# Gate and up projection of an expert over all 512 tokens, in a PSUM bank each, in an eight-core transformer kernel

**Profiler page.** The page is one execution under the profiler, slowest core; times in us unless marked ns, Lnnn a source line. Parts: engine busy times, 40 slices in busy tenths (PEclk is TensorE's granted clock), DMA queues, the critical chain, the costliest instruction groups (busy, mean ns, idle before and its releaser), DMA issues.

```text
span 422.1 us, 7568 instructions; the slowest of 8 cores (418.1 to 422.1 us)
## 1 busy us (share of the span) xinstructions
PE 407.0 (96%) x2712; PEld 235.3 (56%) x2712; DVE 322.4 (76%) x795; ACT 286.6 (68%) x594; POOL 104.5 (25%) x137
## 2 busy tenths in 40 slices
PE   9889999999999999999998999999999999999997
PEld 7773334333343445568654765694543554478976
DVE  3582899899789888888529988968888988475591
ACT  2349999899999997744584255625989888843240
POOL 8556530000000023161220343304000113244340
PEclk9999999999999999999999969999999999999999
DMA  5400000000000000410010004000100000300400
GB/s 132 154 1 3 0 2 0 2 2 2 2 0 2 0 2 2 103 47 2 2 23 9 2 1 149 2 2 9 21 0 2 0 2 15 137 2 26 151 0 26
DMA packets 9590, 10.94 MB, mean 26 GB/s; under 512 B 5529, under 2 KB 8249, under 8 KB 9426
## 3 DMA queue, kind: packets, MB, share of 16 engines
q1 hardware_dynamic: 9266, 10.14, 8.0%
q10 hardware_dynamic: 288, 0.33, 0.2%
HBM read 9.30 MB, written 0.57 MB: 23 GB/s over the span
## 4 chain that ended last, share of the span: by engine, by line
PE 68%; DVE 20%; ACT 4%; POOL 2%; issue 2%; DMA 2%; DVEq 0%; POOLq 0%; ACTq 0%
PE ps L1050 18%; PE ps L1127 9%; PE ps L1070 8%; PE ps L901 8%; PE ps L1032 8%; PE ps L1138 8%; DVE shift L1547 5%; PE ps L895 4%; DVE th L1621 2%; DVE hid L1628 2%; ACT probs L1244 2%; PE ps L908 2%; DMA G<-gates_dram 1%; DVE qk L1428 1%; PE ps L991 1%
## 5 line engine op out<-in xcount | busy, mean ns | idle before, releaser
L1244 ACT ACTIVATE probs<-ps 128x512 f32<-128x512 f32 x384 | 203.5, 625 | 42.2 <-PE ps L1032 39.9
L1547 DVE TENSOR_REDUCE shift<-ps 128x1 f32<-128x512 f32 x256 | 161.7, 682 | 19.9 <-PE ps L1070 16.4
L1050 PE MATMUL ps<-probs,v 128*32 128x512 f32 x768 | 103.0, 609 | 1.2 <-ACT probs L1244 0.6
L1032 PE MATMUL ps<-qT,kT 32*128 32x512 f32 x384 | 92.1, 494 | 0.2 <-ACT probs L1244 0.2
L1070 PE MATMUL ps<-kT,qT 32*128 32x512 f32 x256 | 77.0, 495 | 0.9 <-DVE shift L1547 0.7
L1127 PE MATMUL ps<-xe,w_sb 128*128 128x256 f32 x288 | 69.1, 390 | 0.9 <-POOL xe L1797 0.9
L1127 PEld LDWEIGHTS ps<-xe,w_sb 128*128 128x128 f32 x288 | 53.2, 193 | 18.1 <-issue 7.1
L1032 PEld LDWEIGHTS ps<-qT,kT 32*128 32x128 f32 x384 | 37.5, 181 | 46.3 <-ACT probs L1244 18.8
L1797 POOL TENSOR_TENSOR xe<-xT_m,G 128x512 f32<-128x512 f32 x36 | 45.7, 1275 | 70.6 <-PE ps L1127 36.9
L1321 ACT ACTIVATE th<-ps 128x256 f32<-128x256 f32 x72 | 27.8, 386 | 44.2 <-PE ps L1127 41.2
L1070 PEld LDWEIGHTS ps<-kT,qT 32*128 32x128 f32 x256 | 30.2, 181 | 44.5 <-ACT probs L1244 15.1
(11 more groups left out here) (173 smaller groups left out, 386.4 us busy)
## 6 DMA issues: line engine op xcount, KB each, us to landing
G<-gates_dram SPq DMA_DIRECT2D x8, 768.0 KB, 6.0
w_sb<-in_w SPq DMA_DIRECT2D x1, 1152.0 KB, 9.1
w_sb<-in_w SPq DMA_DIRECT2D x1, 576.0 KB, 13.1
v<-v_tok SPq DMA_DIRECT2D x32, 18.0 KB, 1.9
X<-in_x SPq DMA_DIRECT2D x2, 256.0 KB, 4.2
out<-X SPq DMA_DIRECT2D x2, 256.0 KB, 2.3
wqkv<-in_wqkv ACTq DMA_DIRECT2D x1, 192.0 KB, 4.9
wqkv<-in_wqkv SPq DMA_DIRECT2D x1, 192.0 KB, 4.2
```

The lines of the kernel that those rows point to most:

```text
L1032: nc.tensor.matmul(bank, kT[b][rows, g * S + kc * P:g * S + (kc + 1) * P], qT[b][rows, g * S:(g + 1) * S], start=True, stop=True).then_inc ...
L1050: ins = nc.tensor.matmul(bank[ROWS * j:ROWS * (j + 1), :], v[:, at:at + ROWS], probs[:, n % QUADS, j, :], start=(kc == 0), stop=(kc == TC ...
L1244: nc.scalar.activation(probs[:, quad % QUADS, lane[key], :], side_bank(key), ACT.Exp).then_inc(sem["exp_done"], 1)
L1547: nc.vector.tensor_reduce(negative[:, tc, at:at + 1], side_bank(key), AX_X, ALU.max, negate=True).then_inc(sem["sm_read"], 1)
```

**Timings so far.**

| What | Value |
|---|---|
| median of 3 runs | 423.54 us (423.45 to 423.81) |
| the profiled execution's own time | 423.84 us |
| its span, slowest core | 422.1 us (cores: 418.1 to 422.1) |
| mean granted TensorE clock of the cores | 0.992 to 0.999 |
| TensorE matmul busy | 407.0 us (96%), x2712 |
| TensorE weight load busy | 235.3 us (56%), x2712 |
| VectorE busy | 322.4 us (76%), x795 |
| ScalarE busy | 286.6 us (68%), x594 |
| GpSimd busy | 104.5 us (25%), x137 |
| warm-up matmuls in it | 32.1 us of TensorE, of which 15.2 us in the first 40 us |
| chain that ended last | PE 68%, DVE 20%, ACT 4%, POOL 2% |

**Reference program.**

```python
def _L1_ffn_ref(x, gate_w, w1, w2, w3, w1s, w2s, w3s):   # 8 experts, top 2, and a shared one
    xt = x.reshape(bs * slen, dim)
    scores = softmax(xt @ gate_w.T, axis=1)
    top_scores, sel = top_k(scores, 2)
    ...
    for e in range(8):
        m = (eid == e)[:, None]
        xe = where(m, routed_in, 0.0)            # routed_in: token times its score
        h = silu(xe @ w1[e]) * (xe @ w3[e])
        out_routed += where(m, h @ w2[e], 0.0)
    hs = silu(xt @ w1s[0]) * (xt @ w3s[0])
    out = hs @ w2s[0]
    ...
x = x + 0.5 * _L0_ffn_ref(layernorm(x), ...)     # linear with a low-rank part
x = x + _L0_attn_ref(layernorm(x), ...)          # 16 heads, two softmax steps (S1, S2)
x = x + 0.5 * _L0_ffn_ref(layernorm(x), ...)
x = x + 0.5 * _L1_ffn_ref(layernorm(x), ...)
x = x + _L1_attn_ref(layernorm(x), ...)          # 16 heads, block mask (L1)
x = x + 0.5 * _L1_ffn_ref(layernorm(x), ...)
```

**Patch.** Gate and up projection of an expert become two steps of their own, each one fp32 matmul over all 512 tokens into a bank of its own. Tanh goes straight into the expert's slice of `hid`, and both VectorE operations work there in place, 512 wide; the gate bank is read out after the first, the up bank after the second. The tile `th` goes. `m_down` waits for the last up product of all 512 tokens. The planner's durations for these steps, `LONELY` and the whole table `HURRY` are new, so the order of all steps on all engines is another one; `BIAS` has the value that `DRAINED` had.

```diff
@@ -51,9 +51,10 @@
 WATCHED, ENOUGH = 3400, 0.42
-LONELY = 900
-WORK = {"st": 54, "sm": 54, "pv": 854, "ffn_y": 854, "o_y": 854, "m_logits": 60, "m_gu": 854, "m_down": 1920,
+LONELY = 463
+BIAS = {"full": 100, "row": 100, "col": 100}
+WORK = {"st": 54, "sm": 54, "pv": 854, "ffn_y": 854, "o_y": 854, "m_logits": 60, "m_gu": 854, "m_up": 854, "m_down": 1920,
...
@@ -112,8 +113,8 @@
-    "m_gu": (("pe", 864), ("act", 270), ("dve", 440)),
-    "m_up": (("dve", 415),),
+    "m_gu": (("pe", 864), ("act", 453), ("dve", 707)),
+    "m_up": (("pe", 864), ("dve", 682)),
...
@@ -128,104 +129,98 @@
 HURRY = {
-    ('di', 0, 0): 19200, ('di', 0, 1): 34200, ('di', 0, 2): -9500, ('di', 0, 3): 5200, ('di', 1, 0): 61900,
...
+    ('di', 0, 0): -30200, ('di', 0, 1): 2100, ('di', 0, 2): 6400, ('di', 1, 0): -13800, ('di', 1, 1): -200,
...
@@ -233,7 +228,7 @@
-        "ffn_y": "ffn_rest", "m_gu": "m_up", "m_down": "m_down"}
+        "ffn_y": "ffn_rest", "m_gu": "m_gu", "m_up": "m_up", "m_down": "m_down"}
@@ -365,7 +360,7 @@
-                            hurry = DRAINED
+                            hurry = BIAS[kind]
@@ -444,7 +439,7 @@
-                for owner in (name, "ffn_y", "m_gu"):
+                for owner in (name, "ffn_y"):
@@ -560,7 +555,7 @@
-    past, ups = None, []
+    past = None
...
@@ -576,16 +571,14 @@
-            before = ("m_gu", b, k, e - 2, 1) if e >= 2 else ("m_gu",) + past + (EX - 2 + e, 1) if past else None
+            before = ("m_up", b, k, e - 2) if e >= 2 else ("m_up",) + past + (EX - 2 + e,) if past else None
-            for h in range(2):
-                past_down = ("m_down",) + past + (TC - 1,) if past and not e and not h else None
-                t.step("m_gu", b, k, e, h, after=[("m_xe", b, k, e), (past_down, "pe") if past_down else None,
-                                                  (("m_gu", b, k, e, 0), "pe") if h else (("m_gu", b, k, e - 1, 1), "pe") if e else None],
-                       part_after=[("act", x) for x in ups[-2:-1]])
-                ups.append(t.step("m_up", b, k, e, h, after=[("m_gu", b, k, e, h)] + ups[-1:]))
+            past_down = ("m_down",) + past + (TC - 1,) if past and not e else None
+            t.step("m_gu", b, k, e, after=[("m_xe", b, k, e), (past_down, "pe") if past_down else None,
+                                           (("m_up", b, k, e - 1), "pe") if e else None])
+            t.step("m_up", b, k, e, after=[(("m_gu", b, k, e), "pe")], part_after=[("dve", ("m_gu", b, k, e))])
-            t.step("m_down", b, k, tc, after=[("m_up", b, k, NE, tc // 2), (("m_down", b, k, tc - 1), "pe") if tc else None])
+            t.step("m_down", b, k, tc, after=[("m_up", b, k, NE), (("m_down", b, k, tc - 1), "pe") if tc else None])
...
-        th = [sb(f"th{i}", [P, HALF]) for i in range(2)]
...
@@ -1116,23 +1108,26 @@
                     pe.wait_ge(sem["m_gated"], run_no(b, k) + 1)
                     turn_chunks(("m_bc", b, k, e), [gate[:, tc, e:e + 1].to_broadcast([P, P]) for tc in range(TC)])
-            def m_gu(n, b, k, e, h):
-                run, key = run_no(b, k), ("m_gu", b, k, e, h)
-                if h == 0:
-                    pe.wait_ge(sem["m_xe"], EX * run + e + 1)
-                bank = take_side(key)
-                source = xe[(EX * run + e) % 2][:, HALF * h:HALF * (h + 1)]
-                for i in range(2):
-                    ins = nc.tensor.matmul(bank[:, HALF * i:HALF * (i + 1)], w13_sb[:, e, i, :], source,
-                                           start=True, stop=True)
-                ins.then_inc(full_signal(key), 1)
+            def gated(key, i):
+                b, k, e = key[1:]
+                nc.tensor.matmul(take_side(key), w13_sb[:, e, i, :], xe[(EX * run_no(b, k) + e) % 2][:],
+                                 start=True, stop=True).then_inc(full_signal(key), 1)
+            def m_gu(n, b, k, e):
+                pe.wait_ge(sem["m_xe"], EX * run_no(b, k) + e + 1)
+                gated(("m_gu", b, k, e), 0)
+            def m_up(n, b, k, e):
+                gated(("m_up", b, k, e), 1)
             def m_down(n, b, k, tc):
                 key = ("m_down", b, k, tc)
-                pe.wait_ge(*read(("m_gu", b, k, NE, tc // 2)))
+                pe.wait_ge(*read(("m_up", b, k, NE)))
                 bank = take_side(key)
                 for e in range(EX):
                     ins = nc.tensor.matmul(bank[:, 0:P], hid[:, e, tc * P:(tc + 1) * P], w2_sb[:, e, :],
...
@@ -1311,14 +1306,12 @@
                 act.wait_ge(*filled(key))
                 nc.scalar.activation(G[:, e * S:(e + 1) * S], side_bank(key), ACT.Copy).then_inc(read_signal(key), 1)
-            def m_gu(n, b, k, e, h):
-                key = ("m_gu", b, k, e, h)
+            def m_gu(n, b, k, e):
+                key = ("m_gu", b, k, e)
                 act.wait_ge(*filled(key))
-                if n >= 2:
-                    act.wait_ge(*read(gu_of[n - 2]))
-                nc.scalar.activation(th[n % 2][:], side_bank(key)[:, 0:HALF], ACT.Tanh,
+                nc.scalar.activation(hid[:, e, :], side_bank(key), ACT.Tanh,
                                      scale=0.5).then_inc(sem["m_tanh"], 1)
             play("act", dict(prep=prep, spread=spread, refold=refold, p0_first_dup=p0_first_dup, ffn_xt=ffn_xt, p0_xt=p0_xt, p1_xt=p1_xt, o_t=o_t, m_xt=m_xt, p0_op=p0_op,
...
@@ -1614,19 +1607,19 @@
                                                   ALU.is_equal)
                 ins.then_inc(sem["m_indexed"], 1)
-            def m_gu(n, b, k, e, h):
-                key = ("m_gu", b, k, e, h)
+            def m_gu(n, b, k, e):
+                key = ("m_gu", b, k, e)
                 dve.wait_ge(sem["m_tanh"], n + 1)
-                nc.vector.scalar_tensor_tensor(out=th[n % 2][:], in0=th[n % 2][:], scalar=1.0, in1=side_bank(key)[:, 0:HALF],
-                                               op0=ALU.add, op1=ALU.mult).then_inc(sem["m_gated_part"], 1)
-            def m_up(n, b, k, e, h):
-                key = ("m_gu", b, k, e, h)
-                dve.wait_ge(sem["m_gated_part"], n + 1)
-                nc.vector.tensor_tensor(hid[:, e, HALF * h:HALF * (h + 1)], side_bank(key)[:, HALF:S], th[n % 2][:],
-                                        ALU.mult).then_inc(read_signal(key), 1)
+                nc.vector.scalar_tensor_tensor(out=hid[:, e, :], in0=hid[:, e, :], scalar=1.0, in1=side_bank(key),
+                                               op0=ALU.add, op1=ALU.mult).then_inc(read_signal(key), 1)
+            def m_up(n, b, k, e):
+                key = ("m_up", b, k, e)
+                dve.wait_ge(*read(("m_gu", b, k, e)))
+                dve.wait_ge(*filled(key))
+                nc.vector.tensor_tensor(hid[:, e, :], side_bank(key), hid[:, e, :], ALU.mult).then_inc(read_signal(key), 1)
             def m_down(n, b, k, tc):
...
-                    pool.wait_ge(*filled(gu_of[2 * n - 3]))
+                    pool.wait_ge(*filled(up_of[n - 2]))
```

More of the change, by code:

```diff
@@ L159 @@
-    ('o_t', 1, 0): -33700, ('o_t', 1, 1): -12900, ('o_t',): 200, ('o_y', 0, 1): 1500, ('o_y',): -7800,
[50 rows of a table removed]
-    ('st', 1, 3): -5100, ('st',): 1100, ('state', 0, 0): 12500, ('state', 0, 1): 1800, ('state', 0, 2): 20500,
-    ('state', 0, 3): 33000, ('state', 1, 0): 2400, ('state', 1, 1): 300, ('state', 1, 2): -1300,
[17 rows of a table removed]
+    ('di', 0, 0): -30200, ('di', 0, 1): 2100, ('di', 0, 2): 6400, ('di', 1, 0): -13800, ('di', 1, 1): -200,
+    ('di', 1, 2): 18800, ('di', 1, 3): 1200, ('divide', 0, 1): 14300, ('divide', 0, 2): -37700,
@@ new lines @@
+    ('divide', 0, 3): -2600, ('divide', 1, 0): 20500, ('divide', 1, 1): -3900, ('divide', 1, 2): -4400,
+    ('divide', 1, 3): 1700, ('ff', 0, 0): -42900, ('ff', 0, 1): -18100, ('ff', 1, 0): -10100,
+    ('ff', 1, 1): -54700, ('ffn_aggr', 0, 0): -7600, ('ffn_aggr', 0, 1): 19900, ('ffn_aggr', 1, 0): -11600,
+    ('ffn_aggr', 1, 1): 10800, ('ffn_bias', 0, 0): 1900, ('ffn_bias', 1, 0): 1000, ('ffn_bias', 1, 1): -7800,
+    ('ffn_bias',): 2000, ('ffn_rest', 0, 0): -7900, ('ffn_rest', 0, 1): -1100, ('ffn_rest', 1, 0): -12100,
@@ new lines @@
+    ('ffn_rest', 1, 1): 2700, ('ffn_stats', 0, 1): 24900, ('ffn_stats', 1, 0): 16400, ('ffn_stats', 1, 1): 800,
+    ('ffn_stats',): -13700, ('ffn_xt', 0, 0): 18000, ('ffn_xt', 0, 1): -5500, ('ffn_xt', 1, 0): -9200,
+    ('ffn_xt', 1, 1): 45300, ('ffn_xt',): -45500, ('ffn_y', 0, 1): 1300, ('ffn_y', 1, 0): 2100,
+    ('ffn_y', 1, 1): 9200, ('ffn_y',): -75300, ('fo', 0): -12400, ('fold',): 29100, ('lo', 0): 9400,
+    ('lo', 1): 49100, ('load',): 19600, ('m_', 0, 0): 69400, ('m_', 0, 1): -700, ('m_', 1, 0): 86700,
@@ new lines @@
+    ('m_', 1, 1): 5500, ('m_aggr', 0, 0): 1500, ('m_aggr', 0, 1): 16900, ('m_aggr', 1, 0): 22900,
+    ('m_aggr', 1, 1): -11300, ('m_aggr',): -14300, ('m_bc', 0, 0): 88000, ('m_bc', 0, 1): 700,
+    ('m_bc', 1, 0): 80200, ('m_bc', 1, 1): -39900, ('m_bc',): -42300, ('m_down', 0, 0): 1600,
```

(24 more changed lines are left out.)

**Estimate beforehand.** VectorE was taken to bound the last MoE stage, TensorE and VectorE both to count in the earlier ones. From 423.5 us, 1 us there and 4 us in the overlapped stages came off: 418.5 us, range 413.5 to 423.5.

**Effect.** The kernel now needs 2.3% less time.

The kernel after takes 414.01 us (median of 4 runs, 413.77 to 414.15), the kernel before 423.5 us beside it. The ratio is 0.9771 with a 95% interval from 0.9759 to 0.9784: faster by 9.5 us. The profiled execution took 414.11 us, its span is 412.3 us. In some executions the cores of one die run at a lower clock throughout and take some per cent longer; ratios and intervals leave these out, and they move no median given here by more than 0.2 us.

What follows compares the result with a forecast made beforehand.

Steps and rivals of the forecast that it cites:

- 4 us, mostly from halved weight loads: In the three overlapped MoE stages: most of TensorE's saving and a little of VectorE's, together 4 us.
- 1 us from a faster last MoE stage: Last MoE stage: shorter VectorE work, less longer first steps, the wait of `m_down` and the banks, nets about 1 us.
- Durations of the wide operations: Gate and up steps: a 512-wide VectorE operation on PSUM takes 682 ns, a pair 1.37 us, a tanh about 0.6 us.
- VectorE's 11 us and ScalarE's 6 us: Gate and up steps: 36 wide pairs take about 49 us instead of 60.6 on VectorE; ScalarE loses some 6 us.
- TensorE saves 4 to 7 us because half of the weight loads go: Gate and up matmuls: 72 wide ones at 62 to 65 us instead of 69.1, with half of the weight loads.
- VectorE bounds the last MoE stage: Last MoE stage, nothing overlapping: 18 pairs of VectorE operations fill 15.2 of 16.1 us, with 1.0 us idle.
- 12.3 us replace 15.2: Last MoE stage: 9 experts at 1.37 us of VectorE work each take 12.3 us where 15.2 stood.
- The feared loop over three banks: Third gate projection waits for the first expert's up product: roughly 2.95 us for two experts, perhaps holding 1.48 us each.
- Three MoE stages overlap with attention: Earlier MoE stages run beside attention, with TensorE and VectorE both counting; their saving was put at 4 us.
- The strongest case against the forecast: New order: wide steps delay attention's scores and maxima, softmax starves some 0.3 us an expert over 27, 427 us; slower: 0.13.

**Why the range held and the reasons did not.**

The main cause is the new order of all steps. With the new form played in the old order the kernel took 425.8 us beside 423.95 us, so the form alone gives nothing. With the matmuls, tanh and VectorE operations of the gate and up projections cut back to the old width in the new order it took 415.78 us beside the same 423.95 us, so 8.2 us of the 9.5 us remained. That cut brought back only 4.6 of VectorE's 10.3 us of work; scaled to all of it, the order by itself is worth somewhere from 5.5 to 8.2 us, an estimate. The order feeds ScalarE between 225 and 240 us (10.37 us of work in place of 2.98 on core 2), ends attention 3.0 us earlier there, and leaves 12 experts and not 14.5 behind it.

- **Direction and size.** 418.5 us was forecast, 5 us faster, within 413.5 to 423.5 us; 414.01 us came, 9.5 us faster. The direction was right and the range held it near its lower end, but the larger part of the gain came by another road than the one described. That the range held was luck: its 5 us were 4 us, mostly from halved weight loads, and 1 us from a faster last MoE stage, and neither came.
- **Durations of the wide operations: right.** A pair on VectorE was put at 1.37 us and took 683 + 689 ns; tanh was put at about 0.6 us and took 0.602. VectorE's 11 us and ScalarE's 6 us did leave. In the old order they bought no time: VectorE's work fell by 8.8 us and the kernel did not gain. In the new order they are worth something, as bringing 4.6 us of VectorE's and 2.5 us of ScalarE's work back cost up to 1.8 us.
- **TensorE saves 4 to 7 us because half of the weight loads go: wrong.** The matmul records sum to 69.1 us before and 68.4 us after, and with the matmuls alone split again the kernel took 414.93 us, although its weight loads took 231.2 us and not 203.9. The mean of 480 ns for a 256-wide matmul was read as columns and a load. In the last stage 36 of them took 15.7 us, 436 ns each, and 12 wide ones 10.6 us, 883 ns each: twice the columns, twice the time, with no load to be seen in either. The Trainium skill says in "TensorE: Matmul & The Clock Gate", section "Step-by-step: what each phase is for", that TensorE can pull a weight load ahead of matmuls in flight. By that rule the loads cost next to nothing here, and the run with the matmuls split agrees, at no more than 1 us for 27 us of loads.
- **VectorE bounds the last MoE stage: true of the kernel before, but not of it alone; that 12.3 us replace 15.2: wrong.** Before, 84% of the chain that ended last in this stage ran through VectorE's two operations. But TensorE was as full, busy for 15.7 of 16.1 us. Two engines stood at the same pace of about 1.72 us an expert, and only one was relieved. The starts of VectorE's first operation still lie 1.72 us apart after (390.82, 392.53, 394.25 us), now with 0.3 us of idle time ahead of the later two, and 81% of the chain is TensorE's. The stage ends earlier because it starts earlier. The feared loop over three banks, put at 1.48 us an expert without its working, would have fitted under TensorE's 1.72 us.
- **Three MoE stages overlap with attention: only in part.** The 4 us of saving there were counted on it. On core 2 of the kernel before 5.5 of the 9 experts of the third stage ran after attention had ended, and 2.5 of them moving under it make up most of the 5.3 us by which the part behind attention got shorter.
- **The new order counted only as a danger: wrong.** The strongest case against the forecast was an order that starves softmax and ends at 427 us. The order that came did the opposite. The danger was real for another order: the new steps planned with the old priorities took 428.33 us, with 35.4 us of warm-up matmuls in place of 26.9. Between these two orders of the same steps lie 14 us, more than any saving that was added up from durations.
- **The clock was left out.** The profile before had a slice of 0.91 in the granted clock, and it was shown but not priced. With 7 more warm-up matmuls ahead of that slice the kernel before kept a mean clock of 0.999 or more in the profiled execution and took 422.5 us beside 423.61 us: about 1 us, less what those matmuls cost. The new order, whose cores all show 1.000, has that gain too. The Trainium skill calls the clock in "TensorE: Matmul & The Clock Gate", section "What's actually happening", a gate that depends on how busy TensorE has been. By that rule more matmuls hold the clock, and the run agrees: on core 1 TensorE was busy for 12.31 us of the 14 us from 229 to 243 us where the clock fell between 241 and 242 us, and for 13.77 us where it held. Busy time alone does not decide it, though: in the same execution of the kernel before, core 0 kept full clock after as much work as core 1.

What remains, at least 9.5 - 8.2 = 1.3 us, belongs to the form within the new order. With the matmuls alone split again the kernel took 414.93 us, and with VectorE's operations alone 415.02 us in the one run where no core lost clock. Both are about 1 us above the 414.01 us of the kernel after, which was measured in another round, so this rest can't be shared out. Whether a fresh search of priorities for the old steps would have found an order as good was not tried. That the new order runs at 415.78 us with the old instruction sizes speaks for it, but those still wait for all 512 tokens and use a bank for each projection.

**What to carry to other kernels.**

When a change to a step comes with a new order of everything, price the two apart: replay the old order with the new step, and issue the old instruction sizes in the new order. Then check on the profile how much of the work really came back, as split instructions can overlap. In a kernel whose TensorE is 96% busy, look at what it is busy with: warm-up matmuls are idle time in disguise, and a stretch in which one engine is full and another nearly empty can show what an order may still give. Before relieving an engine that fills a stage, check whether a second engine is just as full there.

**What the runs showed of the hardware.**

- With VectorE's operations split in the new order, two independent ones of 256 columns with no wait between them took 0.75 us together, though each lasted 0.415 us; in the kernel before the alternating, dependent ones took 0.422 and 0.425 us each, one after the other. By the model that the Trainium skill gives in "VectorE: DVE Perf Modes", section "Two Vector instructions with no wait between them", an instruction is held until the earlier ones have finished only in certain cases, such as operands that start in another group of 32 partitions. The halves start in the same partitions and were not held, which agrees.
- Splitting 72 fp32 matmuls of 512 columns into 144 of 256 raised weight loads from 203.9 to 231.2 us and left matmul time at 68.7 us (68.4 before the split).
- Cores that run the same program differed in whether they lost full clock at the same place: in one execution of the kernel before, cores 1, 3, 5 and 7 did between 240 and 243 us, core 4 already between 231 and 233 us, and cores 0, 2 and 6 did not. From 229 to 241 us all of cores 0, 1, 5 and 6 had full clock, and TensorE was busy for 10.56, 10.48, 10.53 and 10.54 us; cores 1 and 5 lost it right behind, cores 0 and 6 kept it. So TensorE's busy time does not tell these cores apart.
- A late load can cost a core twice. With VectorE's operations split in the new order, the gates came late on one core: TensorE started six experts 2.55 us later than on another core, its clock fell behind the idle time, and the same experts took 12.20 us in place of 10.56 us. The core ended at 416.3 us and not at 412.8 us, and it set the time of that run.
